# VectorE's order in an attention and routing loop: the choice of experts, the next image's rows, and choice weights at the end

## The edit

The choice is cut in two. `top_two` (maxima, indices, difference of the two logits) moves from the end of a half into the next half with `la == 1`, after the row statistics and before the normalization; `one_hot` follows the normalization, and TensorE's `counts` follow the turn of the normalized rows. The counts are written to another PSUM bank, and TensorE's wait for their reading moves from the projection to the first row maxima's scores. `normalize_image` (the next image's rows) moves to between the two pairs of row maxima. The exponentials and divisions of the choice weights are done once for all images, before the last stage, and GpSimd's two deviations change places.

```diff
@@ TensorE
             def project(p, a, n):
                 pe.wait_ge(xT_ready[p], c2(n, a))
-                if not first(n) and a == 1:
-                    pe.wait_ge(cnt_read[p], c1(n - 1))
...
                 elif i == 0:
                     pe.wait_ge(qkb_ready[p], c2(n, a))
+                    if a == 1 and not first(n):
+                        pe.wait_ge(cnt_read[p], c1(n - 1))
...
                         scores(hp, ha, hn, 1, 0)
-                    if not first(lnum):
-                        counts(lp, lnum - 1)
-                    if heavy:
                         scores(hp, ha, hn, 1, 1)
                     pe.wait_ge(xh_ready[lp], c2(lnum, 1))
                     turn(lp, 0, xh[lp], xT_ps[lp])
+                    if not first(lnum):
+                        counts(lp, lnum - 1)
                     project(lp, 1, lnum)
@@ ScalarE
                     copy_logits(hp, hn - 1)
-                    act.wait_ge(idx_ready[hp], c1(hn - 1))
-                    act.activation(e2[hp][:, :], dif[hp][:, :], ACT.Exp).then_inc(e2_ready[hp], 1)
@@ GpSimd
                 if la == 1:
                     deviations_twice(lp, lnum)
+                if la == 1:
+                    deviations(1, lp, lnum)
                 if next_image:
                     deviations(0, heavy[0], heavy[2] + 1)
                 if la == 1:
-                    deviations(1, lp, lnum)
                     normalize(1, lp, lnum, h1, xin, xin_ready)
@@ VectorE
-                dve.tensor_tensor(dif[p][:, :], v8[p][:, :, 1], v8[p][:, :, 0], ALU.subtract).then_inc(idx_ready[p], 1)
+                dve.tensor_tensor(dif[:, bass.ds(n * 4 + 2 * p, 2)], v8[p][:, :, 1], v8[p][:, :, 0], ALU.subtract
+                                  ).then_inc(idx_ready[p], 1)
+
+            def one_hot(p, n):
+
                 dve.wait_ge(idx_ready[p], c1(n))
                 dve.tensor_copy(ix[p][:, :, :], i8[p][:, :, 0:2]).then_inc(top_step[p], 1)
...
-                dve.wait_ge(e2_ready[p], c1(n))
-                dve.tensor_scalar(gt[p][:, :, 1], e2[p][:, :], 1.0, None, ALU.add).then_inc(slot_step[p], 1)
-                dve.wait_ge(slot_step[p], n * 7 + 5)
-                dve.reciprocal(gt[p][:, :, 0], gt[p][:, :, 1]).then_inc(slot_step[p], 1)
...
+            def choice_weights():
+
+                both = gate[:, :].rearrange("p (c k) -> p c k", k=2)
+                dve.wait_ge(weight_step, 1)
+                dve.tensor_scalar(weight[1], weight[0], 1.0, None, ALU.add).then_inc(weight_step, 1)
+                dve.wait_ge(weight_step, 2)
+                dve.reciprocal(weight[1], weight[1]).then_inc(weight_step, 1)
...
             def half(light, heavy, more=True):
...
                     statistics(1, lp, lnum, h1)
+                    if not first(lnum):
+                        top_two(lp, lnum - 1)
                     normalize(1, lp, lnum, h1, 1, xh, xh_ready)
                     if not first(lnum):
-                        read_counts(lp, lnum - 1)
+                        one_hot(lp, lnum - 1)
                     if next_image:
                         look_at_image(heavy[0], heavy[2] + 1)
                     if not first(lnum):
+                        read_counts(lp, lnum - 1)
                         find_slots(lp, lnum - 1)
-                    if next_image:
-                        normalize_image(heavy[0], heavy[2] + 1)
                 else:
                     if next_image:
                         look_at_image(heavy[0], heavy[2] + 1)
-                        normalize_image(heavy[0], heavy[2] + 1)
...
-                if more:
-                    for s in range(2):
+                for s in range(2):
+                    if more:
                         for i in range(2):
                             maxima(lp, la, lnum, s, i)
+                    if s == 0 and next_image:
+                        normalize_image(heavy[0], heavy[2] + 1)
...
-                if heavy and heavy[1] == 0 and not first(heavy[2]):
-                    top_two(heavy[0], heavy[2] - 1)
```

More of the change, by code:

```diff
@@ L150, in program @@
         i8 = two("i8", [HALF, 2, 8], U32)
-        dif = two("dif", [HALF, 2])
-        e2 = two("e2", [HALF, 2])
+        dif = sb("dif", [HALF, 2 * B])
         ix = two("ix", [HALF, 2, 2])
@@ L159, in program @@
         pos = two("pos", [HALF, 2, 2])
-        keep = two("keep", [HALF, 2, 2])
         mnp = two("mnp", [HALF, 2, 2])
@@ L164, in program @@
         off = two("off", [HALF, 2, 2])
-        gt = two("gt", [HALF, 2, 2])
         store = sb("store", [128, 2 * B * H])
@@ L170, in program @@
         gate = sb("gate", [HALF, 2 * B * 2])
+        weight = [t[:, :, :].rearrange("p t e -> p (t e)") for t in before]
         with ExitStack() as early:
@@ L269, in program @@
         ohs_ready = sems("ohs_ready")
-        e2_ready = sems("e2_ready")
+        weight_step = sem("weight_step")
         cnt_ps = sems("cnt_ps")
@@ L275, in program @@
         scu_ready = sems("scu_ready")
-        gate_done = sems("gate_done")
+        gate_done = sem("gate_done")
         scat_out = sems("scat_out")
@@ L652, in counts @@
                 o0, o1 = ohs[p][:, 0, :], ohs[p][:, 1, :]
[L653 to L657, removed]
+                pe.matmul(bank(p, 2, HALF, 2 * H, 2 * H + E), trib[:, :], o0, start=True, stop=True)
+                pe.matmul(bank(p, 2, HALF, 2 * H + E, 2 * H + 2 * E), allb[:, :], o0, start=True, stop=False)
+                pe.matmul(bank(p, 2, HALF, 2 * H + E, 2 * H + 2 * E), trib[:, :], o1, start=False, stop=True)
+                pe.matmul(bank(p, 2, HALF, 2 * H + 2 * E, 2 * H + 3 * E), allb[:, :], o0, start=True, stop=False)
+                pe.matmul(bank(p, 2, HALF, 2 * H + 2 * E, 2 * H + 3 * E), allb[:, :], o1, start=False, stop=True).then_inc(cnt_ps[p], 1)
             def half(light, heavy, more=True):
@@ L883, in tail @@
                 for p in range(2):
-                    act.wait_ge(idx_ready[p], c1(n))
-                    act.activation(e2[p][:, :], dif[p][:, :], ACT.Exp).then_inc(e2_ready[p], 1)
+                    act.wait_ge(scu_ready[p], c1(n))
+                act.activation(weight[0], dif[:, :], ACT.Exp).then_inc(weight_step, 1)
             schedule(act, half, tail)
@@ L1085, in _ @@
                 dve.memset(va[p][:, :, :, HD:32], 1.0)
-            dve.memset(dif[0][:, :], 0.0).then_inc(memset_done, 1)
+            dve.memset(dif[:, :], 0.0).then_inc(memset_done, 1)
             def gather_patches(m, i):
@@ L1209, in read_counts @@
                 dve.wait_ge(taken_ready, n * 2 + (p + 1))
-                dve.tensor_tensor(before[p][:, :, :], bank(p, 1, HALF, 0, 2 * E).rearrange("p (t e) -> p t e", t=2),
+                dve.tensor_tensor(before[p][:, :, :], bank(p, 2, HALF, 2 * H, 2 * H + 2 * E).rearrange("p (t e) -> p t e", t=2),
                                   taken[p][:, None, :].broadcast_to([HALF, 2, E]), ALU.add)
-                dve.tensor_tensor(taken[1 - p][:, :], bank(p, 1, HALF, 2 * E, 3 * E), taken[p][:, :], ALU.add
+                dve.tensor_tensor(taken[1 - p][:, :], bank(p, 2, HALF, 2 * H + 2 * E, 2 * H + 3 * E), taken[p][:, :], ALU.add
                                   ).then_inc(cnt_read[p], 1)
@@ L1217, in find_slots @@
             def find_slots(p, n):
+                kept = gate[:, bass.ds(n * 8 + 4 * p, 4)]
                 dve.tensor_tensor(sel[p][:, :, :, :], before[p][:, :, None, :].broadcast_to([HALF, 2, 2, E]),
                                   oh[p][:, :, :, :], ALU.mult).then_inc(slot_step[p], 1)
-                dve.wait_ge(slot_step[p], n * 7 + 1)
+                dve.wait_ge(slot_step[p], n * 4 + 1)
                 dve.tensor_reduce(pos[p][:, :, :], sel[p][:, :, :, :], AX.X, ALU.add).then_inc(slot_step[p], 1)
-                dve.wait_ge(slot_step[p], n * 7 + 2)
-                dve.tensor_scalar(keep[p][:, :, :], pos[p][:, :, :], float(CAP), None, ALU.is_lt)
+                dve.wait_ge(slot_step[p], n * 4 + 2)
+                dve.tensor_scalar(kept, pos[p][:, :, :].rearrange("p t k -> p (t k)"), float(CAP), None, ALU.is_lt)
                 dve.tensor_scalar(mnp[p][:, :, :], pos[p][:, :, :], float(CAP - 1), None, ALU.min).then_inc(slot_step[p], 1)
-                dve.wait_ge(slot_step[p], n * 7 + 3)
+                dve.wait_ge(slot_step[p], n * 4 + 3)
                 dve.scalar_tensor_tensor(slf[p][:, :, :], ix[p][:, :, :], float(STRIDE), mnp[p][:, :, :], ALU.mult, ALU.add)
-                dve.tensor_scalar(off[p][:, :, :], keep[p][:, :, :], -BIG, BIG, ALU.mult, ALU.add).then_inc(slot_step[p], 1)
-                dve.wait_ge(slot_step[p], n * 7 + 4)
+                dve.tensor_scalar(off[p][:, :, :].rearrange("p t k -> p (t k)"), kept, -BIG, BIG, ALU.mult, ALU.add
+                                  ).then_inc(slot_step[p], 1)
+                dve.wait_ge(slot_step[p], n * 4 + 4)
                 if not first(n):
@@ L1232, in find_slots @@
```

(16 more changed lines are left out.)

## The computation

```python
probs = softmax(x2 @ wr)                       # 64 experts
gate_v, gate_i = top_k(probs, 2)
gate_v = gate_v / sum(gate_v, -1)              # choice weights
oh = one_hot(gate_i.reshape(-1), E)
pos = sum((cumsum(oh, 0) - oh) * oh, 1)        # place of a row in its expert's buffer
keep = pos < C
buf = zeros((E, C, H)).at[ef, min(pos, C - 1)].add(tok)
...
ys = y[ef, posc] * (gf * keep)[:, None]
```

## The kernel as it stood

| what | value |
|---|---|
| median of 3 runs | 2880.99 us (2873.3 to 2888.45) |
| the profiled execution | 2873.76 us, span 2871.9 us |
| TensorE products, busy | 2287.6 us (80%) |
| VectorE, busy | 1832.1 us (64%) |
| ScalarE, busy | 1064.3 us (37%) |
| GpSimd, busy | 1496.6 us (52%) |
| chain that ended last, by engine | PE 38%, DVE 21%, issue 15%, POOL 9% |
| one iteration, from one row sum `h` on VectorE to that of the next (997.94 to 1059.76 us) | 61.8 us |
| choice of experts, first part (1057.89 to 1058.93 us) | 1.04 us |
| choice of experts, one-hot part (1058.97 to 1059.84 us) | 0.87 us |
| five count products until the next score product starts (1017.47 to 1017.77 us) | 0.30 us |

### Its profile

The page is one execution under the profiler, slowest core; times in us unless marked ns, Lnnn a source line. Parts: engine busy times, 40 slices in busy tenths (PEclk is TensorE's granted clock), DMA queues, the critical chain, the costliest instruction groups (busy, mean ns, idle before and its releaser), DMA issues.

```text
span 2871.9 us, 66295 instructions
## 1 busy us (share of the span) xinstructions
PE 2287.6 (80%) x19725; PEld 1869.2 (65%) x19726; DVE 1832.1 (64%) x5459; ACT 1064.3 (37%) x2544; POOL 1496.6 (52%) x1834
## 2 busy tenths in 40 slices
PE   3648899888888898888898889888866777777750
PEld 3436677766667776767676677766755777777750
DVE  3347777777777777777777777777763334444448
ACT  0014344344334434344444444443333444444430
POOL 0224655555555555565656655555554445555540
PEclk9769999999999989999999999999988999999985
DMA  7870000000000000000000000000014444411126
GB/s 184 192 140 12 19 12 12 12 12 12 17 11 11 12 12 13 13 9 9 10 10 14 8 9 9 9 10 12 8 40 119 141 139 130 123 53 27 25 49 194
DMA packets 182118, 133.01 MB, mean 46 GB/s; under 512 B 43036, under 2 KB 161385, under 8 KB 182088
## 3 DMA queue, kind: packets, MB, share of 16 engines
q10 hardware_dynamic: 89760, 62.00, 9.2%
q1 hardware_dynamic: 55752, 58.56, 6.7%
q0 software_dynamic: 36576, 12.07, 2.2%
HBM read 78.98 MB, written 68.51 MB: 51 GB/s over the span
## 4 chain that ended last, share of the span: by engine, by line
PE 38%; DVE 21%; issue 15%; POOL 9%; DVEq 6%; ACT 5%; SPq 3%; DMA 2%; ACTq 1%; POOLq 0%
PE ps L561 7%; PE ps L759 5%; PE ps L620 5%; PE ps L766 4%; DVE rt L1268 4%; PE ps L571 4%; POOL slots_x L1010 3%; PE ps L627 3%; PE ps L601 3%; DVEq L1407 2%; POOL rs L965 2%; DVE qkb L1276 2%; DVE stat L1150 2%; ACT big L807 2%; PE ps L634 2%
## 5 line engine op out<-in xcount | busy, mean ns | idle before, releaser
L561 PE MATMUL ps<-qm,keys 128*82 128x164 f32 x4096 | 672.8, 315 | 25.9 <-DVE qm L1321 24.4
L807 ACT ACTIVATE big<-ps 82x656 f32<-82x656 f32 x512 | 362.9, 709 | 738.4 <-PE ps L561 738.4
L561 PEld LDWEIGHTS ps<-qm,keys 128*82 128x82 f32 x4096 | 579.8, 158 | 85.8 <-issue 57.5
L1180 DVE TENSOR_REDUCE mx<-ps 82x4 f32<-82x656 f32 x512 | 413.6, 835 | 163.3 <-PE ps L601 152.4
L1010 POOL DMA_INDIRECT slots_x<-x,scu x256 | 366.7, 1433 | 110.8 <-issue 110.8
L905 ACT ACTIVATE big<-ps,b1c 128x128 f32<-128x128 f32 x912 | 262.2, 368 | 347.9 <-PE ps L759 347.1
L1060 POOL DMA_INDIRECT choice_y<-big,eu x228 | 239.8, 1052 | 288.7 <-DVE big L1403 133.6
L759 PE MATMUL ps<-big,keys 128*128 128x128 f32 x1824 | 257.6, 286 | 140.8 <-DVE big L1396 137.7
L759 PEld LDWEIGHTS ps<-big,keys 128*128 128x128 f32 x1824 | 227.9, 197 | 158.1 <-issue 154.5
L1029 POOL TENSOR_TENSOR qk<-rt 128x656 f32<-128x656 f32 x64 | 143.6, 2244 | 338.8 <-DVE rt L1268 338.8
L1393 DVE COPY keys<-spare 128x512 f32 x228 | 142.7, 626 | 205.7 <-issue 132.6
(11 more groups left out here) (175 smaller groups left out, 3671.6 us busy)
## 6 DMA issues: line engine op xcount, KB each, us to landing
spare<-in_w SPq DMA_DIRECT2D x128, 256.0 KB
slots_x<-zeros ACTq DMA_DIRECT2D x4, 5289.0 KB, 55.2
big<-slots_x ACTq DMA_DIRECT2D x228, 64.5 KB
choice_y<-zeros ACTq DMA_DIRECT2D x32, 328.0 KB
store<-in_x SPq DMA_DIRECT2D x64, 108.0 KB
big<-choice_y ACTq DMA_DIRECT2D x16, 320.0 KB
spare<-choice_y ACTq DMA_DIRECT2D x16, 320.0 KB
slots_x<-x,scu POOLq DMA_INDIRECT x256, 4.0
```

The source lines that it names most:

```text
L561: ins = pe.matmul(bank(p, j, HALF, g * N, (g + 1) * N), keys[p][:, j, g, s * HALF:(s + 1) * HALF], qm[p][:, g, :], start=True, stop=True)
L807: act.activation(pT[p][:, s, 4 * half:4 * half + 4, :].rearrange("p (b g) n -> p b (g n)", b=2), R[p][0:HALF, 2 * half:2 * half + 2, 0:2 * ...
L1180: dve.tensor_reduce(mx[p][:, s, :].rearrange("p (g j r) -> p j g r", g=2, j=4)[:, b:b + 2, :, HD], R[p][0:HALF, b:b + 2, 0:2 * N].rearrang ...
```

## On the chip

Run time went down by 3.2%.

The changed kernel takes 2786.59 us (median of 4 runs, 2782.54 to 2793.38), the kernel before 2877.14 us beside it (2870.29 to 2888.45). The ratio is 0.9684, with a 95% interval of 0.9645 to 0.9723: about 90 us faster.

The account below looks back on a forecast made before the run. The prediction took TensorE to lead the loop's chain of waits, with VectorE's order mattering only where TensorE waits. Gains and prices summed to near zero per iteration, within 0.5 us, times 31: 2874 us, between 2842 and 2900.

Parts of the forecast that it names:

- no change as the likeliest case: Whole kernel: gains and prices in the attention loop sum to near zero per iteration; chance 0.42, against faster 0.36, slower 0.22.
- The next image's rows: Half with the rotation: normalization of 0.6 us put into a 0.28 us hole between the maxima; about 0.1 us not hidden.
- One iteration was taken for all: Attention loop: one iteration of four halves (two images), 61.8 us, was read and its sum multiplied by 31.
- The choice of experts, moved from ahead of the row sum: Before the row sum: sum about 0.65 us earlier, so TensorE's turn some 0.55 us earlier, in one half of four.
- One-hot rows and counts in front of the projection: Between normalized rows and projection: about 1.3 us needed where 1.1 us passed before; costs 0.2 to 0.35 us in both halves.
- The first part of the choice in VectorE's wait: After the row statistics: about 1.1 us of work fits the 1.23 us in which VectorE waited for GpSimd.
- The weights at the end: Four gate operations of 0.16 us each leave a place before a TensorE wait; at the end, few operations during transfers.
- the 15 us that the prediction allowed for its sum either way: Attention loop: the sum of gains and prices lies within 0.5 us either way per iteration, times 31.

## Review

### Why the prediction was wrong

The prediction said 2874 us with no change as the likeliest case; measured were 2786.59 us, about 90 us faster. The main cause is the order on VectorE in the loop over pairs of images. In that loop TensorE's granted clock falls to half in stretches of about 7 us. In a clean iteration, one without such a stretch, the changed kernel takes 57.0 us and not 59.2, 70 us over the loop. 39 us of that are one piece: the next image's normalization no longer waits for GpSimd ahead of a row sum that TensorE needs; with this move alone the clean iteration fell from 59.23 to 57.96 us. With the choice of experts and the choice weights moved and the rest as before it fell to 58.45. The other carrier is TensorE's clock: 17 stretches at half clock in the loop instead of 29, 17 us. With TensorE's waits filled by products that nobody reads, so that the clock stayed whole, the kernel before took 2837.90 us and the changed one 2753.02 us.

- **The next image's rows: wrong, and the largest miss.** The prediction priced the new place, a hole of 0.28 us between the two pairs of row maxima, at 0.1 us, and gave the old place no price. There VectorE waited up to 1.77 us for GpSimd, and the row sum, TensorE's projection of the partners and the rotation stood behind it in its list. With this move alone the kernel took 2789.07 us, and no stretch at half clock was left. In the whole change the half with the rotation fell from 14.07 to 12.83 us. The new place cost nothing: the second pair of maxima starts 2.02 us behind the first and not 1.87, but the sum `qm`, which TensorE's next scores wait for, comes 4.34 us behind the first pair and not 4.33.
- **One iteration was taken for all: wrong.** The iteration that was read, 61.8 us, had two stretches at half clock. The second half's slow end delayed TensorE so far that the normalization's wait, 1.27 us there, cost TensorE nothing, and the first half's slow end delayed the second output product so far that the choice of experts did not hold the second row sum. At whole clock both held.
- **The choice of experts, moved from ahead of the row sum: right, but counted in one half of four.** The turn of the normalized rows on TensorE was expected 0.55 us earlier and came 0.57 earlier, in both halves of the second layer.
- **One-hot rows and counts in front of the projection: mis-sized.** 0.2 to 0.35 us a half was forecast. The projection came 0.50 us earlier where the turn came 0.57 earlier: the price is 0.07 us. From the end of the normalized rows to the projection it was 1.06 us (1096.58 to 1097.64), and not the 1.3 that one-hot rows and counts were given. The one-hot part was done 0.05 us before the counts, the five counts took 0.22 us (1097.42 to 1097.64), and most of this ran while ScalarE made the copy that the projection waits for in any case (until 1097.52).
- **The first part of the choice in VectorE's wait: right.** That wait fell from 1.23 to 0.26 us, and the normalized rows were not held up.
- **The weights at the end: right on the chain, wrong on the time.** Alone they left the clean iteration at 59.18 us, and still the kernel took 2854.60 us instead of 2882.84, with 19 stretches at half clock in place of 29.
- **The clock was in no term of the sum.** It cost 52 us in the loop before, more than the 15 us that the prediction allowed for its sum either way; the lower end of its range, 2842 us, has no term behind it. It also hides part of this change: with the image rows alone the loop took 1815.2 us, with the whole change 1816.7 us, since the other parts' 31 us of shorter iterations came with 17 stretches.

VectorE's list order is what makes the first point. The trace shows it: the row sum's product had ended at 1397.90, and the sum, behind the normalization in the list, started only at 1399.62. The Trainium skill ("TensorE: Matmul & The Clock Gate", "Architectural detail: the array is 16× 32×32, not 1× 128×128") says that VectorE's queue is strictly first in, first out; the trace agrees with those 1.72 us.

What stays open is which iteration falls to half clock. With all waits filled it hardly does (2 stretches before, none after); with one wait filled it does as before (32 and 16); and with the image rows moved alone, and no product added, it never did, though the halves in which it had fallen were as they were. So why that move took the stretches away as well, 50 us, is not shown.

### What to carry to other kernels

Where an engine works through its list in order, price the place that a piece leaves as well as the one it goes to: look for a wait on a third engine that stands ahead of work the leading engine needs. Before reading one iteration as the loop's, list the lengths of all and the granted clock in steps of about a microsecond; sum the clean iteration and the slow stretches apart, or a change to the order and a shift of the clock are taken for one another. If they can't be told apart, fill TensorE's waits in both kernels and compare those.

### What had not been expected of the hardware

Before the change TensorE fell to half clock (1.2 GHz of 2.4) though no wait in the 5.13 us ahead was longer than 0.68 us and it was busy for 4.08 us of them; after the change it was busy for 4.09 of 5.15 us in the same place of an iteration and the clock stayed whole. The Trainium skill ("TensorE: Matmul & The Clock Gate", "Part 1: The HAM clock gate (the "warmup" mystery)") says that the throttled clock is the default and activity releases it. The kernels in which all five of TensorE's waits in the halves of the second layer were filled agree: with products added and nothing else changed the granted clock from 300 to 2000 us was 1.00 and not 0.95, and the loop before took 1859.3 us instead of 1904.2. Not every added product did that: with one wait filled there were 32 stretches and not 29. And the clock stayed whole in one kernel without any added product, the one with the image rows moved alone, 1.00 over the same window.
